# A Mamba block and a routed FFN on eight cores: low-rank products on two column halves of the array, step-size products on two row groups

## The diff under test

The low-rank weights are stored twice side by side (64 columns), and the two token halves of a step go to columns 0 to 63 and 64 to 127 of the array, so that dt comes out in four copies: two in partitions 0 to 63 for the first 512 tokens, two in 64 to 127 for the second. The step-size weights are stored four times, once for each group of 32 partitions, and two units that follow each other read neighbouring groups of 32 rows. The tiles wx and dt are wider or taller for it, and wx, conv_w, conv_b and b_dt have new places.

```diff
-    d["w_x_t"] = C(f["L0_attn_W_x"][:32].T.reshape(16, 128, 32).transpose(1, 0, 2))
-    d["w_dt_t"] = C(f["L0_attn_W_dt"].T.reshape(32, 2048))
+    d["w_x_t"] = C(np.tile(f["L0_attn_W_x"][:32].T.reshape(16, 128, 32).transpose(1, 0, 2), (1, 1, 2)))
+    d["w_dt_t"] = C(np.tile(f["L0_attn_W_dt"].T, (4, 1)))
...
-    sb("wdt", [32, 2048], BF16, R4)
+    sb("wdt", [128, 2048], BF16, R4)
...
-    sb("dt", [32, 2048], BF16, R3 + 118784)
+    sb("wx", [128, 1024], BF16, R3 + 126976)
+    sb("dt", [128, 1024], BF16, R3 + 118784)
...
             for j in range(2):
-                ins = t.matmul(PS[4 + j][0:32, :], T["wx"][:, 32 * s16:32 * s16 + 32],
+                ins = t.matmul(PS[4 + j][64 * j:64 * j + 64, :], T["wx"][:, 64 * s16:64 * s16 + 64],
                                xc[gs % 3][:, 512 * j:512 * (j + 1)], start=(s16 == 0), stop=(s16 == 15),
                                skip_group_check=True)
...
-            t.matmul(dt_buf(u)[0][:], T["wdt"][:, 128 * c:128 * (c + 1)], T["dt"][:, 512 * blk:512 * (blk + 1)],
-                     start=True, stop=True).then_inc(S["sp_pe"], 1)
+            r = 64 * (blk % 2) + 32 * (c % 2)
+            t.matmul(dt_buf(u)[0][:], T["wdt"][r:r + 32, 128 * c:128 * (c + 1)],
+                     T["dt"][r:r + 32, 512 * (blk // 2):512 * (blk // 2 + 1)], start=True, stop=True,
+                     tile_position=(r, 0)).then_inc(S["sp_pe"], 1)
...
             for j in range(2):
-                v.tensor_copy(T["dt"][:, 1024 * hh + 512 * j:1024 * hh + 512 * (j + 1)],
-                              PS[4 + j][0:32, :]).then_inc(S["dt_ve"], 1)
+                v.tensor_copy(T["dt"][64 * j:64 * j + 64, 512 * hh:512 * (hh + 1)], PS[4 + j][64 * j:64 * j + 64, :]
+                              ).then_inc(S["dt_ve"], 1)
```

More of the change, by code:

```diff
@@ L77 @@
     "x_loc": [TT, D], "w_in_t": [32, 128, 8, 128], "conv_w_p": [128, 64], "conv_b_p": [128, 16],
-    "w_x_t": [128, 16, 32], "w_dt_t": [32, 2048], "b_dt_p": [128, 16], "w_out_t": [128, 16, 1024],
+    "w_x_t": [128, 16, 64], "w_dt_t": [128, 2048], "b_dt_p": [128, 16], "w_out_t": [128, 16, 1024],
     "w_r_t": [128, 32], "w1_t": [64, 128, 2048], "b1_p": [128, 128], "wo_t": [32, 128, 1024],
@@ L132, in build @@
             ("id_bf", [128, 128], BF16, 256), ("up_bf", [128, 128], BF16, 256),
-            ("one_bf", [128, 128], BF16, 256), ("conv_w", [128, 64], F32, 256),
-            ("conv_b", [128, 16], F32, 64), ("b_dt", [128, 16], F32, 64),
-            ("wx", [128, 512], BF16, 1024), ("wrt", [128, 32], BF16, 64), ("b1", [128, 128], F32, 512),
+            ("one_bf", [128, 128], BF16, 256), ("b1w", [128, NWIN * 32], F32, 4 * NWIN * 32),
+            ("wrt", [128, 32], BF16, 64), ("b1", [128, 128], F32, 512),
             ("ktab", [128, K_COLS], F32, 4 * K_COLS), ("negh", [128, 1], F32, 32),
@@ L155, in build @@
     assert offs["rowh"] - offs["iota"] == 512
-    sb("b1w", [128, NWIN * 32], F32, offs["conv_w"])
-    assert offs["wrt"] - offs["conv_w"] >= NWIN * 128
+    sb("conv_w", [128, 64], F32, offs["b1w"])
+    sb("conv_b", [128, 16], F32, offs["b1w"] + 256)
+    sb("b_dt", [128, 16], F32, offs["b1w"] + 320)
     R4 = o
@@ L391, in pool @@
                 if i == 7:
-                    g.dma_start(out=T["wx"][:].rearrange("p (k f) -> p k f", f=32),
+                    g.dma_start(out=T["wx"][:].rearrange("p (k f) -> p k f", f=64),
                                 in_=dr["w_x_t"][:]).then_inc(S["smallw"], 16)
```

## What the kernel has to compute

```python
xz = einsum('bld,ed->ble', layernorm(x), W_in); xs, z = split(xz)          # 1024 -> 2 x 2048
xc = silu(causal_conv4(xs, conv_w) + conv_b)
dt = einsum('ble,fe->blf', xc, W_x)[..., :32]                              # low-rank product, 2048 -> 32
a  = softplus(einsum('blr,er->ble', dt, W_dt) + b_dt)                      # step-size product, 32 -> 2048
out = einsum('ble,de->bld', xc * a * silu(z), W_out) + layernorm(x)
x  = x + layernorm(out)
x  = x + layernorm(top1_expert_ffn(layernorm(x)))                          # 4 experts, 1024 -> 4096 -> 1024
```

## Where the time went without the edit

| | |
|---|---|
| median of 3 runs | 1052.29 us (1052.17 to 1084.46) |
| profiled execution | time 1051.87 us, span 1049.9 us on core 3; cores 1035.3 to 1049.9 us |
| granted TensorE clock | 0.959 to 0.963 |
| busy, 75 to 265 us (steps) | PE 186.10 of 190.00 us, DVE 141.38, ACT 110.92 |
| busy, 265 to 470 us (output projection, routing) | PE 182.19 of 205.00 us, DVE 163.83, ACT 135.51 |
| chain that ended last | PE 80%, of it L624 21%, L686 8%, L663 1%, L677 1% |
| L663 matmuls | 64, median 384 ns each |
| L677 matmuls | 64, median 384 ns each |
| idle of TensorE before L677, 300 to 410 us | 4.3 us in 3 waits for ScalarE |

### One profiled run, no edit

How to read it: one execution, slowest core, us unless ns; L and a number is a source line. 1 busy time by engine, 2 the same in 40 slices (tenths; PEclk the granted TensorE clock), 3 DMA queues, 4 the chain that set the end, 5 groups by cost and what they waited for, 6 DMA issues and landing times.

```text
span 1049.9 us, 18488 instructions; the slowest of 8 cores (1035.3 to 1049.9 us)
## 1 busy us (share of the span) xinstructions
PE 939.8 (90%) x6405; PEld 546.6 (52%) x6405; DVE 617.2 (59%) x1673; ACT 523.8 (50%) x974; POOL 269.1 (26%) x401
## 2 busy tenths in 40 slices
PE   2799999899999999922789999999999999999991
PEld 1344444344334444411678888888886444444440
DVE  4598676578666999883455455555553020254853
ACT  4465544577868785430156455555555000065863
POOL 4232211111015555524311111111113211134441
PEclk9899999999999999966999999999999999999996
DMA  9777558576343556518387666666668987987561
GB/s 229 156 133 131 76 70 111 73 108 101 60 81 111 180 193 208 183 61 227 84 133 120 103 118 117 118 120 115 122 120 137 243 113 110 171 190 235 173 222 71
DMA packets 54242, 142.51 MB, mean 136 GB/s; under 512 B 6179, under 2 KB 14627, under 8 KB 54150
## 3 DMA queue, kind: packets, MB, share of 16 engines
q0 software_dynamic: 41472, 101.83, 53.1%
q1 hardware_dynamic: 12678, 39.50, 12.3%
HBM read 183.62 MB, written 29.36 MB: 203 GB/s over the span
## 4 chain that ended last, share of the span: by engine, by line
PE 80%; DVE 9%; issue 4%; DMA 3%; ACT 2%; POOL 0%; SPq 0%; DVEq 0%; ACTq 0%; POOLq 0%
PE ps L789 23%; PE ps L624 21%; PE ps L579 11%; PE ps L686 8%; PE ps L604 5%; PE ps L593 5%; DVE wc L1097 2%; PE ps L663 1%; PE ps L677 1%; PE ps L760 1%; DMA x<-x_loc 1%; DVE acc L986 1%; PE ps L774 1%; DMA xg<-ln_tok,idxw 1%; DVE oh L892 1%
## 5 line engine op out<-in xcount | busy, mean ns | idle before, releaser
L789 PE MATMUL ps<-xsT,wc 128*128 128x256 bf16 (+1 forms) x2728 | 272.9, 259 | 7.4 <-DVE wc L1097 3.6
L789 PEld LDWEIGHTS ps<-xsT,wc 128*128 128x128 bf16 x2728 | 231.7, 98 | 48.2 <-DVE wc L1097 16.8
L1306 ACT ACTIVATE h<-ps,b1w 128x256 f32 (+1 forms) x352 | 157.3, 447 | 167.3 <-PE ps L789 111.7
L624 PE MATMUL ps<-lnT,win 128*128 128x512 bf16 (+1 forms) x1152 | 235.7, 361 | 5.3 <-issue 3.7
L1097 DVE COPY wc<-wq 128x512 bf16 x682 | 158.5, 288 | 125.3 <-PE ps L789 110.6
L624 PEld LDWEIGHTS ps<-lnT,win 128*128 128x128 bf16 x1152 | 101.8, 99 | 136.5 <-issue 25.8
L986 DVE SCALAR_TENSOR_TENSOR acc<-xs,conv_w,acc 128x512 f32<-128x512 bf16 x192 | 129.8, 744 | 0.0
L686 PE MATMUL ps<-wout,y 128*128 128x512 bf16 x512 | 117.6, 383 | 0.0
L579 PE MATMUL ps<-wq,h 128*128 128x512 bf16 x512 | 110.7, 379 | 1.7 <-ACT h L1306 1.7
L1238 ACT ACTIVATE junk<-Y,fsc 128x1024 bf16<-128x1024 f32 x32 | 36.5, 1140 | 148.3 <-DVE fsc L953 143.1
L486 POOL DMA_DIRECT2D wq<-w_t x64 | 34.2, 535 | 274.8 <-DVE wc L1097 236.3
(11 more groups left out here) (166 smaller groups left out, 971.2 us busy)
## 6 DMA issues: line engine op xcount, KB each, us to landing
wq<-w_t POOLq DMA_DIRECT2D x64, 512.0 KB, 6.1
x<-x_loc SPq DMA_DIRECT2D x32, 512.0 KB, 5.8
win<-w_in_t POOLq DMA_DIRECT2D x64, 256.0 KB, 4.6
x_tok<-x SPq DMA_DIRECT2D x16, 512.0 KB, 7.2
lb_tok<-lbo SPq DMA_DIRECT2D x16, 512.0 KB, 6.4
wq<-wo_t POOLq DMA_DIRECT2D x16, 512.0 KB, 7.1
h<-wo_t POOLq DMA_DIRECT2D x7, 1024.0 KB, 12.5
wout<-w_out_t POOLq DMA_DIRECT2D x8, 512.0 KB, 6.3
```

Source lines behind the costliest of these rows:

```text
L624: ins = t.matmul(PS[q % 4][:, 0:n], win[slot][:, 128 * k:128 * (k + 1)], lnT[:, k, c0:c0 + n], start=(k == 0), stop=(k == 7))
L789: ins = t.matmul(ps_slot(s), wc[:, 512 * s + 128 * k:512 * s + 128 * (k + 1)], xs_slot(s)[:, 4 * kh + k, :], start=(kh == 0 and k == 0 and ...
L1306: s.activation(h[:, bass.ds(v + hrow(m), width(w))], ps, AF.Gelu, bias=T["b1w"][:, 32 * w + m:32 * w + m + 1]).then_inc(S["g_act"], 1)
```

## A guess before measuring

TensorE was taken to set the pace where the change acts. 64 pairs at 0.16 us sum to a gain of 10.2 us, giving a forecast of 1042.5 us, range 1037 to 1050.

## Measured

Run time went down by 0.58%.

The changed kernel took 1043.88 us (median of 20 runs) against 1051.59 us for the kernel before (20 runs on the same chips). The ratio is 0.9942 with a 95% interval of 0.9924 to 0.996, so the gain is 6.1 us (4.2 to 8.0). The profiled execution took 1043.42 us, its slowest core spans 1041.4 us, and the cores run from 1032.6 to 1041.4 us at a granted clock of 0.956 to 0.962. Busy time of TensorE fell from 939.8 to 926.2 us, 13.6 us, more than twice the gain in time.

The account below looks back on a forecast made before the run.

Parts of the forecast that it names:

- The two products of a pair run side by side, and each pair gains 0.16 us: Low-rank and step-size pairs on TensorE: separate array parts overlap two matmuls, likely gain 0.16 us, at best 0.219 us.
- a late second start of 0.06 us: Within each pair: the second product still starts some 0.06 us late, half of the 0.11 us of the pair's two loads.
- the rival that column halves are fed in turn: Low-rank pairs: only row groups run together, column halves go in turn, leaving half the gain, 5 us; no separate chance given.
- A changeover of 0.10 us follows a product on part of the array: After each pair on TensorE: next weights wait for a quarter-array product to leave, about 0.10 us.
- Nearly all pairs lie on the TensorE path; after 300 us only three step-size products waited for ScalarE, 4.3 us in all: Chain of waits, 120 to 410 us: nearly all 64 pairs on TensorE's path, except three step-size products, 4.3 us.
- 64 pairs at 0.16 us, 10.2 us in all: Whole change: 32 low-rank and 32 step-size pairs at 0.16 us save 10.2 us, at best 14 us.
- The expert stage is untouched, and the larger weight transfers are off the path: Outside the pairs: the expert stage stays as it was and larger weight transfers are off the path; no size given.

Follow-up runs that it names:

- the low-rank pairs alone: Changed kernel, but the two step-size units of a pair read the same 32-row group: 1047.93 us against 1049.87 us for the kernel before, ratio 0.9972.

## Afterwards

### Why the prediction was right on the time and wrong on the count of pairs

**The main cause.** The change makes all 64 pairs faster, and the time falls by what some 30 of them save (6.07 us at 0.20 us each), because at the others an engine other than TensorE already set the pace. Low-rank pairs pay in full in the first 15 steps, where no other engine interferes: 15 pairs gained 118.53 - 115.56 = 2.97 us, 0.20 us each. The step-size pairs, with 0.21 us each, bring 1.7 us instead of 6.5: with their two halves put back on the same rows and nothing else changed, the stretches that hold 31 of the 32 pairs grew by only 1.71 us. Twelve of them, in the later tiles of the output projection, gained nothing; with GpSimd's add of the shortcut cut to half its columns in both kernels, the same twelve gained 2.55 us.

**The two products of a pair run side by side, and each pair gains 0.16 us.** The prediction allowed for a late second start of 0.06 us. Side by side was right, and there is nearly no late start: a low-rank pair fell from 0.54 to 0.34 us, a step-size pair from 0.53 to 0.32 us. Both kinds overlap, so the rival that column halves are fed in turn fell. Two step-size products on the same 32 rows still took 0.53 us. The gain of a pair was mis-sized: 0.20 to 0.21 us.

**A changeover of 0.10 us follows a product on part of the array.** Half right. With both low-rank products at all 128 columns, in series, the pair took 0.44 us, but the block of 40 projection matmuls ahead of it took 7.10 us instead of 7.21: there is a changeover on entry too, 0.11 us. Full width in series (0.44 + 7.10 = 7.54 us a step) is as fast as two column halves side by side (0.34 + 7.22 = 7.56 us). In the first 15 steps it even took 0.18 us less. So the gain of the low-rank part isn't parallel work as such: before, each pair paid two matmuls in series and both changeovers; column halves save one matmul, 0.20 us, and full width saves the two changeovers, 0.21 us. The Trainium skill, "TensorEngine Tiling (Array Packing)", Key Properties, says that changing the tiling mode, not just the tile, drains TensorE; by that rule both ends of a pair cost, and the runs agree, with 0.10 us on exit and 0.11 us on entry.

**Nearly all pairs lie on the TensorE path; after 300 us only three step-size products waited for ScalarE, 4.3 us in all.** This is the step that failed. It looked for waits of the pairs themselves, and took a chain that ran almost wholly through TensorE as proof that TensorE set the pace. The figure was misread too: the matmuls waited once, 1.7 us, and the other 2.6 us are two waits of the weight loads. And the chain of the kernel before had a piece of VectorE in the output projection, a small operation that takes 1.92 us:

```profile
342.40 1.92 DVE oh L892
```

Three places held the gain back:

- In the later steps ScalarE also works off batches of softplus, two step-size pairs each. The end of a batch, in the kernel before and then in the changed one:

```profile
203.40 0.60 PE L677 MATMUL ps<-dt,wdt 32*128 32x512 bf16 x2
203.82 1.24 ACT L1280 ACTIVATE ps<-ps,b_dt 128x512 f32<-128x512 f32 x2 [0.80 <-PE ps L677]
207.47 1.07 ACT L1273 CAST xs<-ps 128x512 bf16<-128x512 f32 x2
207.49 0.60 PE L663 MATMUL ps<-xc,wx 128*32 128x512 bf16 x2
208.20 7.07 PE L624 MATMUL ps<-lnT,win 128*128 128x512 bf16 x32
```

```profile
200.86 0.48 PE L679 MATMUL ps<-dt,wdt 32*128 32x512 bf16 x2
201.29 1.24 ACT L1283 ACTIVATE ps<-ps,b_dt 128x512 f32<-128x512 f32 x2 [0.38 <-PE ps L679]
204.83 0.41 PE L664 MATMUL ps<-xc,wx 128*64 128x512 bf16 x2
204.94 1.07 ACT L1276 CAST xs<-ps 128x512 bf16<-128x512 f32 x2
205.66 7.07 PE L625 MATMUL ps<-lnT,win 128*128 128x512 bf16 x32 [0.42 <-ACT xs L1276]
```

  From the batch's second step-size pair to the projection behind the next low-rank pair it is 4.80 us in both (208.20 - 203.40, 205.66 - 200.86). ScalarE starts on that pair's softplus and then casts xs, which frees the bank that the projection writes. In the kernel before TensorE already came 0.17 us too early (0.71 us behind the start of the low-rank pair, not 0.54), in the changed one 0.49 us (0.83, not 0.34). So what the step-size pair and the low-rank pair inside this span save, 0.41 us a batch, is lost. Ten steps with four batches gained 2.05 us, which is (10 + 8) pairs at 0.20 to 0.21 us, 3.7 us, less 4 x 0.41. In sum TensorE waited in the changed kernel, from 192 to 290 us (line waited for, us in total, times, longest us):

```profile
PE ps L625 <- ACT xs L1276: 2.1, 5, 0.4
```

  With the low-rank pairs alone TensorE waited there too, 1.5 us in five times.
- At the start of the output projection a step-size product waits for the last softplus, which hangs on the convolutions of the last steps: ahead of its last SiLU ScalarE waited 2.62 us for VectorE. TensorE came earlier and waited longer, 2.53 us instead of 1.71 us, and the second half tile (16 matmuls, the output projection of 128 tokens on half of the columns) starts 8.40 us after the 30th low-rank pair in both kernels.
- From the 10th to the 22nd half tile 12 faster pairs gained 0.00 us. A tile took 9.57 us in both kernels, by a loop of other engines. These are pieces of it from the chain of the changed kernel:

```profile
354.02 1.93 DVE oh L895
357.64 0.62 PE ps L710 x8
358.29 1.01 ACT ln2T L1191
360.82 0.63 ACT a L1290
361.82 0.83 DVE lbo L1109
363.59 1.92 DVE oh L895
```

  VectorE's small operation oh (L895) ends only with GpSimd's add of the shortcut (2.35 us). Then come the rest of the routing on VectorE, the transposes of ln2 on TensorE (L710), copy, exp and ln of the softplus on ScalarE, an add over ln2 and the choice of the expert on VectorE, and oh again. TensorE's own work was only 0.18 us under it (9.57 - 9.39), so its chain looked closed. With GpSimd's add over half the columns the same twelve pairs were worth 2.55 us; so that add is in the loop. What releases its start is not shown: ScalarE's norm ended at 362.78 us, GpSimd's own small operation ahead of it at 363.17, and it started at 363.13. The 0.85 us by which the last ten half tiles grew I read as the lead of TensorE on that loop, given back. It fits that with the pairs back on the same rows they took 43.24 us, as before, and with the half add 40.74 us in both kernels.

**64 pairs at 0.16 us, 10.2 us in all.** Measured 6.1 us. A size taken too small (0.16 for 0.20 to 0.21) and a count taken too large (64 for about 30) partly cancel, which is luck. The sum of the stretches is 2.97 + 0.20 + 2.05 + 0 + 1.70 + 0 - 0.85 = 6.07 us. The forecast of 1042.5 us lies near 1043.88 us also because it started from 1052.29 us, the median of three runs, and not from 1049.71 us. The range of 1037 to 1050 us held the time because it allowed for half the gain, if for another reason (column halves fed in turn).

**The expert stage is untouched, and the larger weight transfers are off the path.** Nothing in the stretches speaks against it: their sum up to the last half tile agrees with the whole measured gain, as closely as its interval of 4.2 to 8.0 us can tell.

### What to carry to other kernels

A chain that runs through one engine without gaps doesn't prove that this engine sets the pace: look for a loop of other engines with the same period, and ask how far the engine's own work lies above that of the loop, since that distance is all that a saving on the engine can bring. Here TensorE's own work lay 0.18 us a tile below the loop, and the saving brought nothing. A pair of small products among full-array matmuls paid here at both ends for the change of array shape, 0.10 and 0.11 us, so padding them to full width is a rival worth a run before packing them side by side. A saving is best counted by stretches between fixed points of the traces, which here agreed within 0.06 us from core to core, while whole runs scattered by several us.

### What the runs showed of the hardware

- Two matmuls of 512 columns on different column halves, or on different row groups of 32, took 0.32 to 0.34 us to the next full-array matmul, changeover included; two on the same row group took 0.53 us, two at full width 0.44 us.
- A VectorE operation on 128x4 bf16 elements took 1.92 us when it started 0.46 us into a GpSimd add of 2.35 us, and 0.83 us when that add was cut to 1.26 us; both times it ended with the add, within 0.03 us. In another order a tensor_tensor on 128x4 took 2.27 us in the same way. Where no such add ran, the two took 0.25 and 0.16 us. The Trainium skill, "SBUF — State Buffer", Who interferes with whom, says that the two engines share a port pair, held for a whole instruction by the one that has it, and that the other fully blocks; the ends measured here agree.
- After the wait of 3.73 us ahead of the 17th low-rank pair the granted clock on the slowest core of the changed kernel was 0.63 from 187 to 194 us, between the two levels of 2.4 and 1.2 GHz on average, after 1.00 ahead of the wait, and the next 32 projection matmuls took 9.50 us instead of 7.08. On other cores, after the same wait, they took 7.08 us at a clock of 1.00. This alone moves a core by 2.4 us.
